# A mixture of 64 experts routed in two parts of the tokens instead of three, with a ring of five groups

## What was changed

The parts become two of three chunks each, and each part's number of blocks is rounded up to whole groups of four rather than to whole turns of the ring: 132 blocks, 33 groups a part. The ring has five buffers of rows and weights; SyncE's loads are written out for each group instead of in a loop over the turns. The number of choices of each expert in a tile, before one reduction over a strided view, is summed by three additions of slices. The sizes of `slots_in` and `slots_out` follow the number of blocks.

```diff
-PARTS2 = 3
-RING2 = 4
+CUT2 = (3, 3)
+PARTS2 = len(CUT2)
+RING2 = 5
 def part_blocks(E):
-    group = RING2 * GROUP2
-    return -(-((NTOK // PARTS2) * TOP2 + (P - 1) * E) // (P * group)) * group
+    return [-(-(chunks * LC * TOP2 + (P - 1) * E) // (P * GROUP2)) * GROUP2 for chunks in CUT2]
...
+    chunk0 = [sum(CUT2[:h]) for h in range(PARTS2 + 1)]
+    tile0 = [QT * i for i in chunk0]
+    block0 = [sum(part_blocks(E)[:h]) for h in range(PARTS2 + 1)]
+    group0 = [n // G for n in block0]
+    BLOCKS = max(part_blocks(E))
+    ALL = group0[-1]
+    FILLS = -(-(max(CUT2) * LC) // P)
...
         def mixes_behind(n):
-            if n < GROUPS:
+            h = part_of(n)
+            if h == 0:
                 return []
-            h, at = n // GROUPS - 1, n % GROUPS
-            due = lambda j: min(GROUPS - 1, ((j + 1) * GROUPS) // NTP)
-            return [h * NTP + j for j in range(NTP) if due(j) == at]
+            last = len(groups(h)) - 1
+            due = lambda j: min(last, ((j - tile0[h - 1] + 1) * (last + 1)) // len(tiles(h - 1)))
+            return [j for j in tiles(h - 1) if due(j) == n - group0[h]]
...
-            def load(h, turn, r, fresh):
-                n = h * GROUPS + RING * turn + r
-                if not fresh:
+            def load(n):
+                h, r = part_of(n), n % RING
+                if n >= RING:
                     sp.wait_ge(rows_turned, n - RING + 2)
                 sp.dma_start(rows[r][:], slots_in[ts(n, G * P), :].rearrange("(b p) d -> p b d", p=P)).then_inc(rows_in[r], 16)
-                if not fresh:
+                if n >= RING:
                     sp.wait_ge(y_done, n - RING + 2)
...
             for h in range(PARTS2):
                 sp.wait_ge(table_ready, h + 2)
-                sp.wait_ge(scattered[h], 16 * NTP * TOP)
-                if h == 0:
-                    for r in range(RING):
-                        load(0, 0, r, True)
-                with sp.Fori(1 if h == 0 else 0, GROUPS // RING) as turn:
-                    for r in range(RING):
-                        load(h, turn, r, False)
+                sp.wait_ge(scattered[h], 16 * len(tiles(h)) * TOP)
+                for n in groups(h):
+                    load(n)
...
-                dve.tensor_reduce(both[h % 2][:, mine, :], oh[h % 2][:, mine, :, :].rearrange("p q t e -> p q e t"), AX_X, ALU.add)
+                ones = oh[h % 2][:, mine, :, :]
+                dve.tensor_tensor(half_oh[:], ones[:, :, 0:TOP // 2, :], ones[:, :, TOP // 2:TOP, :], ALU.add)
+                dve.drain()
+                dve.tensor_tensor(both[h % 2][:, mine, :], half_oh[:, :, 0, :], half_oh[:, :, 1, :], ALU.add)
+                dve.drain()
+                dve.tensor_tensor(both[h % 2][:, mine, :], both[h % 2][:, mine, :], half_oh[:, :, 2, :], ALU.add)
                 dve.drain()
...
-            for j in range(NTT - NTP, NTT):
+            for j in tiles(PARTS2 - 1):
                 mixes(j)
-                if j % QT == 0 and j > NTT - NTP:
+                if j % QT == 0 and j > tile0[PARTS2 - 1]:
                     add(j // QT - 1)
```

More of the change, by code:

```diff
@@ L2749, in swiglu_moe @@
         gate = c.sb("gate", [TT, NTT, TOP])
-        oh = [c.sb(f"oh{h}", [TT, NTP, TOP, E]) for h in range(2)]
-        both = [c.sb(f"both{h}", [TT, NTP, E]) for h in range(2)]
-        chunk_sum, upto = c.sb("chunk_sum", [TT, E]), [c.sb(f"upto{h}", [TT, NCP, E]) for h in range(2)]
+        most = [max(CUT2[h::2]) for h in range(2)]
+        oh = [c.sb(f"oh{h}", [TT, QT * most[h], TOP, E]) for h in range(2)]
+        both = [c.sb(f"both{h}", [TT, QT * most[h], E]) for h in range(2)]
+        chunk_sum, upto = c.sb("chunk_sum", [TT, E]), [c.sb(f"upto{h}", [TT, most[h], E]) for h in range(2)]
+        half_oh = c.sb("half_oh", [TT, QT, TOP // 2, E])
         over = c.sb("over", [TT, E, FILLS])
@@ L2790, in swiglu_moe @@
         block = c.block()
-        chunks = lambda h: range(h * NCP, (h + 1) * NCP)
+        chunks = lambda h: range(chunk0[h], chunk0[h + 1])
+        tiles = lambda h: range(tile0[h], tile0[h + 1])
+        groups = lambda h: range(group0[h], group0[h + 1])
+        part_of = lambda n: [h for h in range(PARTS2) if n in groups(h)][0]
         def mixes_behind(n):
-            if n < GROUPS:
+            h = part_of(n)
+            if h == 0:
                 return []
-            h, at = n // GROUPS - 1, n % GROUPS
-            due = lambda j: min(GROUPS - 1, ((j + 1) * GROUPS) // NTP)
-            return [h * NTP + j for j in range(NTP) if due(j) == at]
+            last = len(groups(h)) - 1
+            due = lambda j: min(last, ((j - tile0[h - 1] + 1) * (last + 1)) // len(tiles(h - 1)))
+            return [j for j in tiles(h - 1) if due(j) == n - group0[h]]
         def stores_before(part, p):
-            return len([n for n in range((part + 1) * GROUPS) if n % 2 == p])
+            return len([n for n in range(group0[part + 1]) if n % 2 == p])
         @block.gpsimd
@@ L2826, in _ @@
                             pool.indirect_dma_start(out=slots_in, out_offset=bass.IndirectOffsetOnAxis(ap=slot[:, j, t:t + 1], axis=0),
-                                                    in_=xtok[:, j, :], in_offset=None, bounds_check=PARTS2 * BLOCKS * P - 1,
+                                                    in_=xtok[:, j, :], in_offset=None, bounds_check=block0[-1] * P - 1,
                                                     oob_is_err=False).then_inc(scattered[h], 16)
@@ L2831, in _ @@
                     pool.wait_ge(stored[p], 16 * stores_before(h, p) + 1)
-                for j in range(h * NTP, (h + 1) * NTP):
+                for j in tiles(h):
                     if j >= GOT:
@@ L2837, in _ @@
                                                 in_offset=bass.IndirectOffsetOnAxis(ap=slot_back[:, j, t:t + 1], axis=0),
-                                                bounds_check=BLOCKS * P - 1, oob_is_err=False).then_inc(fetched[j % GOT], 16)
+                                                bounds_check=(block0[h + 1] - block0[h]) * P - 1, oob_is_err=False).then_inc(fetched[j % GOT], 16)
         @block.sync
@@ L2842, in _ @@
             sp.dma_start(sw[:], shared_w.rearrange("e d f -> d e f")).then_inc(sw_in, 16)
-            def load(h, turn, r, fresh):
-                n = h * GROUPS + RING * turn + r
-                if not fresh:
+            def load(n):
+                h, r = part_of(n), n % RING
+                if n >= RING:
                     sp.wait_ge(rows_turned, n - RING + 2)
                 sp.dma_start(rows[r][:], slots_in[ts(n, G * P), :].rearrange("(b p) d -> p b d", p=P)).then_inc(rows_in[r], 16)
-                if not fresh:
+                if n >= RING:
                     sp.wait_ge(y_done, n - RING + 2)
                 for b in range(BY_ACT, G):
-                    e = sp.value_load(table[0:1, h, bass.ds((RING * turn + r) * G + b, 1)], min_val=0, max_val=E - 1)
+                    e = sp.value_load(table[0:1, h, bass.ds((n - group0[h]) * G + b, 1)], min_val=0, max_val=E - 1)
                     sp.dma_start(w[r][:, b, :], W[ts(e, 1), :, :].rearrange("o d f -> d (o f)")).then_inc(w_in[r], 16)
@@ L2885, in starts @@
             def starts(h):
-                pe.wait_ge(onehot, (h + 1) * NCP + 1)
-                pe.matmul(small_ps[0:TT, 0:E], k.ones[0:TT, 0:TT], upto[h % 2][:, NCP - 1, :], start=True, stop=True).then_inc(totalled, 1)
+                pe.wait_ge(onehot, chunk0[h + 1] + 1)
+                pe.matmul(small_ps[0:TT, 0:E], k.ones[0:TT, 0:TT], upto[h % 2][:, CUT2[h] - 1, :], start=True, stop=True).then_inc(totalled, 1)
                 pe.wait_ge(taken_ready, h + 2)
@@ L2893, in positions @@
             def positions(h, i):
-                at, out = i - h * NCP, cum_ps[i % 2]
+                at, out = i - chunk0[h], cum_ps[i % 2]
                 if i >= 2:
@@ L3021, in _ @@
                 act.wait_ge(shifted, h + 2)
-                part = odds[:, ts(h, NTP), :]
+                part = odds[:, tile0[h]:tile0[h + 1], :]
                 act.activation(part, part, ACT.Exp).then_inc(odds_ready, 1)
@@ L3033, in load @@
             def load(n):
-                h, r = n // GROUPS, n % RING
+                h, r = part_of(n), n % RING
                 if n >= RING:
@@ L3037, in load @@
                 for b in range(BY_ACT):
-                    e = act.value_load(table[0:1, h, bass.ds((n % GROUPS) * G + b, 1)], min_val=0, max_val=E - 1)
+                    e = act.value_load(table[0:1, h, bass.ds((n - group0[h]) * G + b, 1)], min_val=0, max_val=E - 1)
                     act.dma_start(w[r][:, b, :], W[ts(e, 1), :, :].rearrange("o d f -> d (o f)")).then_inc(w_in_act[r], 16)
@@ L3055, in result @@
                 act.wait_ge(y_ready, n + 2)
-                act.dma_start(slots_out[n // GROUPS][ts(n % GROUPS, G * P), :].rearrange("(b p) d -> p b d", p=P), y[p][:]).then_inc(stored[p], 16)
```

(32 more changed lines are left out.)

## The program it belongs to

```python
def _swiglu_ffn(x, wg, wu, wd):
    return jax.nn.silu(x @ wg) * (x @ wu) @ wd
x = hidden_states.reshape(-1, d)            # 2880 x 128
for e in range(NS):                         # NS = 2
    shared = shared + _swiglu_ffn(x, sWg[e], sWu[e], sWd[e])
probs = jax.nn.softmax(x @ Wr, axis=-1)
top_w, top_i = jax.lax.top_k(probs, K)      # K = 6 of E = 64
top_w = top_w / jnp.sum(top_w, axis=-1, keepdims=True)
gate = jnp.zeros((N, E)).at[jnp.arange(N)[:, None], top_i].set(top_w)
for e in range(E):
    routed = routed + _swiglu_ffn(x, Wg[e], Wu[e], Wd[e]) * gate[:, e:e + 1]
out = shared + routed + x
```

## Where the time went without the edit

| | |
|---|---|
| time, median of 3 (lowest to highest) | 2463.1 us (2461.75 to 2467.34) |
| profiled execution: its time | 2456.5 us |
| profiled execution: its span | 2455.0 us |
| mean granted TensorE clock | 0.767 of full speed |
| busy PE / PEld / DVE | 1758.3 / 1265.5 / 965.1 us |
| busy ACT / POOL | 736.7 / 592.1 us |
| HBM read / written | 184.13 / 66.87 MB |

### Profiler output for the unedited kernel

One profiled execution on the slowest core, in us unless ns is written; L12 is line 12 of the kernel. 1 busy time (PEld: TensorE's weight loads), 2 busy tenths in 40 slices (PEclk: granted clock), 3 DMA queues, 4 the chain that ended last, 5 costly groups with the idle time before them and its releaser, 6 DMA issues. The chain is left out here.

```text
span 2455.0 us, 39279 instructions
## 1 busy us (share of the span) xinstructions
PE 1758.3 (72%) x11580; PEld 1265.5 (52%) x11580; DVE 965.1 (39%) x2563; ACT 736.7 (30%) x1825; POOL 592.1 (24%) x718
## 2 busy tenths in 40 slices
PE   3699983656995539993395568777875199896694
PEld 2455542322552439993353436777774044564683
DVE  1166655552543422224774553233443201553100
ACT  1255551036543004441022012222221054551051
POOL 0000000010100432225400677144252500220414
PEclk8699995867656559996597569989997599655596
DMA  1390000500002017772100137999995200000283
GB/s 40 120 291 8 1 2 8 194 6 5 2 2 53 21 41 219 226 229 64 27 1 7 41 101 237 295 282 316 291 317 177 57 3 0 1 2 1 65 267 85
DMA packets 291392, 252.00 MB, mean 103 GB/s; under 512 B 27907, under 2 KB 269285, under 8 KB 291160
## 3 DMA queue, kind: packets, MB, share of 16 engines
q1 hardware_dynamic: 210738, 169.55, 23.6%
q10 hardware_dynamic: 60800, 40.64, 5.4%
q0 software_dynamic: 19712, 40.01, 5.3%
HBM read 184.13 MB, written 66.87 MB: 102 GB/s over the span
## 5 line engine op out<-in xcount | busy, mean ns | idle before, releaser
L2964 PE MATMUL moe_bank<-moe_xT,moe_w 128*128 128x128 f32 x1344 | 188.7, 299 | 73.9 <-issue 57.8
L2964 PEld LDWEIGHTS moe_bank<-moe_xT,moe_w 128*128 128x128 f32 x1344 | 174.2, 210 | 84.2 <-issue 73.1
L2836 POOL DMA_INDIRECT moe_got<-slots_out,moe_slot_back x144 | 154.9, 1076 | 244.3 <-issue 167.1
L2826 POOL DMA_INDIRECT slots_in<-moe_xtok,moe_slot x144 | 149.2, 1036 | 78.4 <-issue 43.6
L3185 DVE COPY moe_xT<-moe_bank 128x512 f32<-128x512 f32 x84 | 58.0, 691 | 230.3 <-PE moe_bank L2952 230.3
L1729 PE MATMUL expert_y_ps<-expert_w,expert_hid 128*90 128x128 f32 x1024 | 122.8, 273 | 0.0
L1761 ACT ACTIVATE expert_hid<-expert_hid_ps,moe_b1T 128x180 f32<-128x180 f32 x256 | 84.3, 412 | 120.9 <-PE expert_hid_ps L1717 120.9
L3046 ACT ACTIVATE moe_act_g<-moe_bank 128x512 f32<-128x512 f32 x84 | 50.2, 597 | 227.6 <-PE moe_bank L2964 227.6
L281 ACT ACT_TABLE_LOAD x11 | 14.1, 1283 | 335.2 <-PEq L80 335.2
L1729 PEld LDWEIGHTS expert_y_ps<-expert_w,expert_hid 128*90 128x90 f32 x1024 | 113.6, 159 | 0.1
L566 POOL TENSOR_TENSOR h<-h,lstm_h1T 128x64 f32<-128x64 f32 x45 | 20.9, 464 | 340.8 <-DVE lstm_h1T L542 340.8
(11 more groups left out here) (540 smaller groups left out, 3871.7 us busy)
## 6 DMA issues: line engine op xcount, KB each, us to landing
moe_w<-in_L_ffn_W SPq DMA_DIRECT2D x252, 192.0 KB, 3.9
expert_w<-in_L_ffn_w SPq DMA_DIRECT2D x128, 256.0 KB, 3.5
slots_in<-zeros SPq DMA_DIRECT2D x1, 21504.0 KB, 78.1
moe_rows<-slots_in SPq DMA_DIRECT2D x84, 256.0 KB, 4.6
slots_out<-moe_y ACTq DMA_DIRECT2D x84, 256.0 KB
moe_w<-in_L_ffn_W ACTq DMA_DIRECT2D x84, 192.0 KB
sink_gates<-gate_rows SPq DMA_DIRECT2D x6, 1920.0 KB, 8.2
experts_w<-in_L_ffn_W SPq DMA_DIRECT2D x16, 514.0 KB
```

The costliest lines, as they stand in the source:

```text
L2826: pool.indirect_dma_start(out=slots_in, out_offset=bass.IndirectOffsetOnAxis(ap=slot[:, j, t:t + 1], axis=0), in_=xtok[:, j, :], in_offset ...
L2836: pool.indirect_dma_start(out=got[j % GOT][:, t, :], out_offset=None, in_=slots_out[h], in_offset=bass.IndirectOffsetOnAxis(ap=slot_back[: ...
L2964: mm = pe.matmul(up_ps[p][f][:, b * P:(b + 1) * P], w[r][:, b, f * P:(f + 1) * P], xT[p][:, b * P:(b + 1) * P], start=True, stop=True)
```

## Measured

The edit saved 3.7% of the run time.

The changed kernel takes 2371.2 us (median of 4, 2370.7 to 2377.4) against 2462.6 us: a ratio of 0.963 (95% interval 0.961 to 0.965), 91 us less. The prediction had 2391 us, 2374 at the lowest. The profiled executions have spans of 2369.6 us after and 2455.0 us before, 85.4 us less.

| stage | before | after | change |
|---|---|---|---|
| up to the first group's up matmuls | 1486.9 | 1471.0 | -15.9 |
| first to last up matmul of the groups | 388.1 | 284.5 | -103.6 |
| from there to the last addition into `h` | 78.6 | 111.4 | +32.8 |
| all that follows | 501.4 | 502.7 | +1.3 |

A forecast was written before the change was run, and what follows sets the result against it. The prediction took the expert groups to be bound by their transfers, with the DMA engines full. Fewer groups (-84), an earlier start (-20) and a longer tail (+33) gave -71 us: 2391 us, between 2374 and 2410.

The forecast's parts named there:

- 18 expert groups less: Expert groups: two parts of 33 replace three of 28, at an unchanged pace 84 us less.
- that the transfers bind the groups, and the pace stays: Expert groups: DMA engines full at 1.01, TensorE not the limit; pace unchanged at 4.68 us a group.
- the fifth buffer: Ring of the expert groups: filled before the start, it gives back about the 4 us waited at the second part.
- The start: Routing before the groups: they can start some 20 us earlier, near 1467 us.
- The counting by additions: Routing on VectorE: three additions take about 1.7 us instead of the reduction's 2.74, six times, giving 6 us.
- the one chain of routing that fell away: Routing on VectorE: one part's fixed chain, 10.4 us, and a 3.2 us wait go, 13.6 us together.
- the scatters would hardly forbid the start: First part's rows: 72 scatters at 1.3 us from about 1360 end near 1455, before the groups' start.
- The tail: Last part's results: 12 tiles instead of 8, 24 more unhidden gathers at 1.07 + 0.30 us, 33 us lost.
- The wait at the second part: Second part's first tile: due a group earlier, some 4 us of waiting.
- its terms in the forecast: Cut into two parts: 84 us gained by fewer groups, 13.6 by one routing chain less, 33 lost in the tail.

## Looking back

### Why the time fell by more than was forecast

**The cause.** The kernel became 91 us faster for three reasons, of which the forecast priced the first two well and held the third for nothing. There are 18 expert groups less (84 groups to 66; 18 x 4.68 = 84 us). The groups start 15.9 us earlier, against which 24 more gathers stand uncovered at the end (+32.8 us). And the groups run at a pace of 4.38 us instead of 4.68, some 19 us over 65 steps, because two limits on starting their loads were lifted together: SyncE's own instructions, and the ring of four buffers. (The pace of 4.68 us is 388.1 us over the 83 steps between 84 groups.)

**The step that failed: that the transfers bind the groups, and the pace stays.** The forecast read the DMA engines' share of 1.01 as a full resource. The changed kernel moved 364 GB/s at a share of 1.10 in one stretch, where the old one had 305 at 1.01. What was full was SyncE: it waited for 9.7 of 370 us. Once the ring was filled, its loads of rows followed one another every 4.80 us, and 4.68 us of that were its own work, which is this spacing less its waits. In the changed kernel its loads stand outside a loop, the registers and branches of the loop are gone, the loads follow every 4.38 us, and the own work is 4.25 us. This is a place where the Trainium skill's page "Runtime: NRT & Kernel Launch", section "Instruction fetch mechanics", says that a taken branch can stall the fetch of instructions, and that this is one reason why control flow at run time is expensive and kernels prefer to be unrolled. The trace agrees that the loop costs, 0.4 us of SyncE's time a group, but mainly in register operations (492 against 198 on the look-up's line, for 252 and 198 look-ups) and little at its 20 branches of 45 ns, one in four groups.

**The term that was sized at nothing: the fifth buffer.** It was priced at about 4 us, as a group filled ahead of the start, given back by a longer wait for the first gathered tile. It was not even filled by then: the first group's up matmuls began at 1471.0 us, and SyncE had only just begun to load the third group.

```profile
1462.47 0.38 SPq L2855 DMA_DIRECT2D moe_rows<-slots_in  x1
...
1466.52 0.44 SPq L2855 DMA_DIRECT2D moe_rows<-slots_in  x1
...
1470.33 0.44 SPq L2855 DMA_DIRECT2D moe_rows<-slots_in  x1
```

Its worth lay in the pace. With a ring of four put back into the changed kernel it took 2383.7 us, by the ratios 15.5 us more, and the pace was 4.71 us again; SyncE then waited for finished groups for 29.6 of 290 us. Neither edit does it alone. In the old kernel with three parts, the written-out loads alone gave a pace of 4.54 us and by the ratio 17.7 us of time; a ring of five alone gave 4.60 us, with SyncE hardly ever at rest (6.9 of 370 us); the two together with the counting by additions, three parts kept, gave 4.19 us (one execution). Over 83 steps that is 11, 6 and 40 us. A ring of six added nothing that can be measured (2369.9 us, 4.35 us a group).

The first four kernels of the table have three parts. The columns on SyncE are means of a group, from the first load after the ring was filled to the last. The times come from more than one chip, so the ratio to the kernel before stands beside them.

| kernel | groups | pace, us | SyncE from load to load, us | its waits, us | its own work, us | time, us (ratio) |
|---|---|---|---|---|---|---|
| before: loop, ring of four | 84 | 4.68 | 4.80 | 0.12 | 4.68 | 2462.6 (1) |
| loop, ring of five | 90 | 4.60 | 4.77 | 0.08 | 4.69 | 2479.3 (1.006) |
| written out, ring of four | 84 | 4.54 | 4.67 | 0.41 | 4.26 | 2442.0 (0.993) |
| written out, ring of five, additions | 84 | 4.19 | 4.35 | 0.19 | 4.16 | 2406.7 (0.980) |
| two parts, written out, ring of four | 66 | 4.71 | 4.74 | 0.49 | 4.26 | 2383.7 (0.969) |
| the changed kernel | 66 | 4.38 | 4.38 | 0.13 | 4.25 | 2371.2 (0.963) |

The Trainium skill's page "DMA: Bandwidth & Descriptors", section "Issuing engines are not separate DMA queues", says that starting transfers from several engines saves only the sequencer's time of starting them, which is usually small beside the transfer. A single start is small here too: 333 ns for a weight load, which landed 3.9 us after its issue in the median of the old kernel. But a load of rows and three weight loads with their look-ups and register operations kept SyncE busy for 4.68 us, nearly the whole group.

**The start.** It was forecast 20 us earlier and is 15.9. The routing's last step, the table of owners (which expert owns which block), ended 14.6 us earlier; the other 1.3 us lie in what follows it.

```profile
L3141 DVE CAST moe_table<-moe_bank x3: 262/263/263, 1363.8 to 1447.9; 1x112 int32<-1x112 f32 x3
L3149 DVE CAST moe_table<-moe_bank x2: 283/283/283, 1377.5 to 1433.3; 1x132 int32<-1x132 f32 x2
```

The counting by additions took 0.8 us less each of six times instead of 1.0 (4.7 us instead of 6). That leaves 9.9 us for the one chain of routing that fell away, instead of 13.6. The chains left are each 0.5 us longer (11.2 us from the last choice to the first places, before 10.7), which is 1.0 of the 3.7 us missing; where the rest lies was not traced. That the scatters would hardly forbid the start was right: they ended later than forecast, SyncE's first load stood behind them until 1462.5 us, and yet the first group waited 0.9 us for its weights and for nothing else but the shared experts. What the scatters did cost is the head start of the ring.

**The tail.** 24 gathers at 1.37 us were forecast to cost 33 us, and the stretch from the last up matmul to the last addition grew by 32.8.

**The wait at the second part.** Its first tile came due before its gathers had landed, as foreseen, but at 9.8 us and not 4. The timeline of the changed kernel shows VectorE waiting for the gather, and TensorE behind it:

```profile
1636.35 0.29 DVE L3209 TENSOR_SCALAR moe_mix<-moe_got,moe_gate 120x128 f32<-120x128 f32 x1 [9.05 <-DMA moe_got<-slots_out,moe_slot_back]
...
1639.77 2.08 PE L2977 MATMUL moe_bank<-moe_w,moe_hid 128*128 128x128 f32 x8 [9.80 <-DVE moe_hid L3199]
```

**What the cut into two parts gave.** With three parts and all else as in the changed kernel it took 0.980 of the old kernel's time (one execution), with two 0.963: some 40 us for the cut itself, less than the 65 that its terms in the forecast sum to (84 and 14 gained, 33 lost). By the stages of the two traces, the groups took 63.4 us less (347.9 against 284.5) instead of 84, they started 8.3 us earlier (1479.3 against 1471.0) instead of 14, and the tail grew by the 33 us. At the faster pace 18 groups are only 75 us (18 x 4.19), and the 65 steps left are 0.19 us slower each, 12 us.

By what the traces show, these 12 us are a lost head start; no run tested it. SyncE's loads follow one another at nearly the same 4.35 us with three parts and 4.38 with two. But with three parts all five buffers had been loaded by about 1441 us, 38 us ahead of the first group, and SyncE began to load the sixth group 0.7 us ahead of the first up matmuls (1478.6 against 1479.3 us). With two parts its loads had to wait for the scatters of half the tokens, until 1462.5 us, and the sixth group's came 11.0 us behind the first up matmuls (1482.0 against 1471.0): 11.7 us of the 12.

**What stays open.** It is not settled what holds the groups when SyncE is relieved of the look-ups, with the experts taken from constants (and so not the blocks' own weights): the pace then went to 4.13 us only, with SyncE waiting for 118 of 265 us, mostly for finished groups, and the transfers at 343 GB/s. The ring or the transfers may be it. The trace has signs of the transfers: a start of a weight load took 452 ns in the median instead of 333, TensorE waited 20 times for weights to land (15.2 us), and ScalarE waited 47 times for an earlier store of results to land before it could copy the next (61.0 us, in the changed kernel 16 times and 18.3 us). So the two buffers of results may be a limit too. No run lifted one of these by itself.

### What to carry to other kernels

Before a stage is called bound by transfers, look at how long the queue that starts them stands still: a queue that hardly ever waits (here 9.7 of 370 us) can itself be the limit, whatever the DMA engines' share says. Two limits that lie close together hide each other, so that each edit alone gives a part (here 11 and 6 us by the pace) and both together much more (40 us); price them together. A deeper ring gives a head start only if its loads may begin early enough to fill it. Work taken out of a stage is worth what it takes at the new pace, not at the old one.

### What the runs showed of the hardware

The busy share of the DMA engines is no gauge of what is left in them: at a share of 1.01 they moved 305 GB/s, at 1.10 they moved 364. A look-up of one word of a table by SyncE took 270 ns in the median, but up to 1237 ns (old kernel) and 1330 ns (changed kernel) while the groups' transfers ran; of the old kernel's first twelve, ahead of the groups, the longest took 503 ns. Starting a weight transfer of 192 KB took 333 ns in the median of both kernels, and 452 ns where SyncE had no look-ups to do between the starts.
